# First attention: invert four row sums instead of 128 spread ones, and spread them with four products against the identity

## The edit

DVE's reciprocal reads and writes the four sums of each row, 128 x 4, in place of 128 x 128. PE no longer turns a 128 x 128 tile: for each head one product has that head's column of inverses, repeated 32 times by a stride of zero, as its weights and the identity as its moving operand, and writes 32 partitions of the same place in PSUM. The copy by ACT, the multiplication by DVE and all waits stay as they are.

```
-        g_rsum = sb1("g_rsum", [P, 2, GH, GD])
+        g_rsum = sb1("g_rsum", [P, 2, GH])
...
-                    dve.reciprocal(g_rsum[:, T % 2, :, :], g_sum[:, T % 2, :].unsqueeze(2).to_broadcast([P, GH, GD])
-                                   ).then_inc(a_rsum, 1)
+                    dve.reciprocal(g_rsum[:, T % 2, :], g_sum[:, T % 2, :]).then_inc(a_rsum, 1)
...
                 def o_turn(T):
                     pe.wait_ge(a_rsum, T + 1)
-                    pe.transpose(odd[:, DIM:2 * DIM],
-                                 g_rsum[:, T % 2, :, :].rearrange("p h d -> p (h d)"), ident[:, :]).then_inc(a_oTp, 1)
+                    for h in range(GH):
+                        mm = pe.matmul(odd[GD * h:GD * h + GD, DIM:2 * DIM],
+                                       g_rsum[:, T % 2, h:h + 1].to_broadcast([P, GD]), ident[:, :], start=True, stop=True)
+                    mm.then_inc(a_oTp, 1)
```

## The program it belongs to

```
def _L0_attn_ref(x, norm_w, Wq, Wk, Wv, Wo, gate, log_temperature):
    # D_MODEL = 128, N_HEADS = 4, N_KV_HEADS = 2, HEAD_DIM = 32
    h = _rmsnorm(x, norm_w)
    q, k, v = ...                       # k and v repeated for the pairs of heads
    attn = jnp.einsum('bhqd,bhkd->bhqk', _l2norm(q), _l2norm(k)) * jnp.exp(log_temperature)
    attn = jnp.where(causal, attn, -jnp.inf)
    attn = jax.nn.softmax(attn, axis=-1)
    out = jnp.einsum('bhqk,bhkd->bhqd', attn, v).transpose(0, 2, 1, 3).reshape(B, L, D)
    return x + gate * (out @ Wo)
```

## The kernel as it stood

| what | before |
|---|---|
| time, median of 3 runs | 1806.75 us (1803.77 to 1808.51) |
| the profiled execution: its time, and its span | 1806.08 us, 1804.3 us |
| busy over the whole span | PE 1677.0 us (93%), DVE 1592.7 (88%), POOL 1325.2, ACT 1240.7 |
| `inverse` of the first tile starts / of the last tile starts | 47.0 us / 167.4 us |
| 60 to 90 us, busy of 30 us | DVE 26.55, PE 26.84, ACT 22.59 |
| 90 to 120 us, busy of 30 us | DVE 23.05, PE 24.29, ACT 19.96 |
| 120 to 150 us, busy of 30 us | DVE 27.09, PE 25.72, ACT 23.22 |
| granted clock, 30 to 150 us | 1.00 |

### One profiled run, no edit

The page is one execution under the profiler, slowest core; times in us unless marked ns, Lnnn a source line. Parts: engine busy times, 40 slices in busy tenths (PEclk is TensorE's granted clock), DMA queues, the critical chain, the costliest instruction groups (busy, mean ns, idle before and its releaser), DMA issues. The chain is left out here.

```text
span 1804.3 us, 78858 instructions
## 1 busy us (share of the span) xinstructions
PE 1677.0 (93%) x32896; PEld 1252.0 (69%) x32896; DVE 1592.7 (88%) x2674; ACT 1240.7 (69%) x1928; POOL 1325.2 (73%) x861
## 2 busy tenths in 40 slices
PE   4878689899999999999999999999999999999985
PEld 3555456677777777777777777777777777777764
DVE  3886888899999999999999999999999999999972
ACT  2766566677677776777767777677776777767753
POOL 2311776688787887878878788787887878878760
PEclk9999999999999999999999999999999999999986
DMA  4000122222222121222222222222222222212211
GB/s 134 1 2 1 38 68 62 52 53 67 53 67 66 51 68 44 69 71 52 68 52 54 71 61 68 53 60 55 68 69 55 60 61 55 70 44 54 55 39 49
DMA packets 90313, 101.10 MB, mean 56 GB/s; under 512 B 33426, under 2 KB 48400, under 8 KB 90000
## 3 DMA queue, kind: packets, MB, share of 16 engines
q1 hardware_dynamic: 90256, 100.29, 21.8%
HBM read 20.54 MB, written 1.05 MB: 12 GB/s over the span
## 5 line engine op out<-in xcount | busy, mean ns | idle before, releaser
L983 POOL TENSOR_TENSOR rnorm<-ssm,minus_half 128x16 f32<-128x16 f32 x192 | 600.7, 3136 | 8.5 <-DVE ssm L1280 8.4
L1490 PE MATMUL slot<-wqkv,xsT 128*128 (+1 forms) x1152 | 572.2, 607 | 21.4 <-DVE x L1338 15.6
L976 POOL TENSOR_TENSOR qk<-qk,qk_sin 128x1024 f32<-128x1024 f32 x192 | 454.2, 2366 | 121.4 <-DVE qk_sin L1263 121.4
L1490 PEld LDWEIGHTS slot<-wqkv,xsT 128*128 128x128 f32 x1152 | 194.4, 192 | 135.9 <-issue 100.0
L1289 DVE TENSOR_TENSOR qk<-qk,rnorm 128x1024 f32<-128x1024 f32 x192 | 238.1, 1240 | 45.9 <-POOL rnorm L983 23.8
L1255 DVE TENSOR_TENSOR qk<-slot,rot_l 128x1024 f32<-128x1024 f32 x192 | 233.5, 1216 | 18.1 <-issue 8.6
L1263 DVE TENSOR_TENSOR qk_sin<-slot,rot_l 128x1024 f32<-128x1024 f32 x192 | 233.0, 1214 | 0.0
L1273 DVE TENSOR_REDUCE ss<-squares 128x16 f32<-128x1024 f32 x192 | 227.9, 1187 | 0.0
L1551 PEld LDWEIGHTS slot<-PT,Vw 64*64 64x64 f32 x9216 | 190.1, 136 | 48.2 <-issue 48.1
L1563 PEld LDWEIGHTS slot<-wo,oT 128*128 128x128 f32 x1536 | 188.2, 193 | 46.2 <-issue 37.2
L1029 POOL TENSOR_TENSOR probs<-probs,rtotal 128x512 f32<-128x512 f32 x96 | 100.2, 1044 | 156.3 <-DVE rtotal L1324 156.3
(11 more groups left out here) (150 smaller groups left out, 3248.9 us busy)
## 6 DMA issues: line engine op xcount, KB each, us to landing
Vw<-V SPq DMA_DIRECT2D x384, 128.0 KB, 2.4
Vw<-V SPq DMA_DIRECT2D x384, 64.0 KB, 2.0
wqkv<-in_L_ffn_Wqkv SPq DMA_DIRECT2D x30, 256.0 KB
wo<-in_L_ffn_Wo SPq DMA_DIRECT2D x24, 128.0 KB
xs<-x SPq DMA_DIRECT2D x48, 56.0 KB
w<-in_L_ffn_W SPq DMA_DIRECT2D x6, 341.0 KB, 2.9
wqkv<-in_L_ffn_Wqkv SPq DMA_DIRECT2D x1, 1536.0 KB
qk<-in_L_attn_x SPq DMA_DIRECT2D x4, 256.0 KB, 2.9
```

Of the source, the lines that this page charges most:

```text
L976: pool.tensor_tensor(out=qk[:, b, which, :], in0=qk[:, b, which, :], in1=qk_sin[:, which, :], op=ALU.add).then_inc((uq_done, uk_done)[whic ...
L983: pool.tensor_tensor(out=rnorm[:, b, h], in0=ssm[:, b, h], in1=minus_half[:, h], op=ALU.pow).then_inc((rq_done, rk_done)[which], 1)
L1490: mm = pe.matmul(at[:, BANK * h:BANK * h + BANK], xsT[:, b * P:(b + 1) * P], w, start=True, stop=True)
```

## Forecast, written ahead of the run

DVE and PE were taken as nearly equally full in the first attention: 6.1 us plus about 1, less a quarter, gives 5.5 us; less PE's partly hidden cost, net about 5. Predicted 1801.5 us, 8 in 10 between 1797 and 1806.

## On the chip

Faster: a run takes 0.67% less time than it did.

The changed kernel takes 1794.57 us, median of six runs (1788.55 to 1797.91), against 1806.51 us for the kernel before in six runs: a ratio of 0.9933, 95% interval 0.9913 to 0.9954. It is faster by about 12 us, more than twice the forecast, and outside the forecast range. The profiled execution has a span of 1789.6 us against 1804.3.

A forecast was written before the change was run, and what follows sets the result against it.

The forecast's parts named there:

- the six layers follow unchanged: After the first attention: nothing else moves, so the six layers were given no change in time.
- The direct gain: First attention, DVE: the shorter reciprocal frees 12.2 us, of which 5.5 us was expected back; net about 5 us.
- 0.76 us: First attention, DVE: the least time each tile's reciprocal frees when cut from 128 columns to 128 x 4.
- eight tiles of sixteen: First attention: tiles in stretches where DVE never idles, counted as giving back 0.76 us each, 6.1 us.
- three more: First attention: three tiles with the reciprocal partly exposed, adding about 1 us; the other five counted as hidden.
- a quarter off: First attention: PE, nearly as full as DVE, takes back perhaps a quarter of the gain, leaving 5.5 us.
- The forecast's own example: First attention: reciprocal at 121.42, next row maximum at 122.28; DVE goes straight on, so its time was expected back.
- The cost on PE: First attention: four overlapping products replace one turning; ACT's copy 0.05 us later at most, 0.8 us over sixteen tiles.
- The alternative feared: First attention, PE: stride-zero weights or serial products delay each copy 0.8 us, 12 us in all, 1813 us; slower: chance 0.05.

## Afterwards

### Why the prediction was wrong

**The main cause.** The measured gain of 12 us (ratio 0.9933, 0.9913 to 0.9954) is for the most part not the work of the change in the first attention. The change adds 224 instructions to PE's program, and so moves all of PE's later code against points, about 256 instructions apart, at which PE can stop for nothing the profile shows: for 1.0 to 3.1 us in the traces taken. The stops lie in the first and last steps of the six layers; in the steady steps between them, which a loop runs, none of 0.9 us or more was seen. Where they lie they are on the path, and a lower clock follows some of them. With 224 instructions of useless filler on PE near 17 us and no part of the change the kernel took 1790.5 us against 1807.4 before (ratio 0.9907, 0.9871 to 0.9943); with 256 it took 1806.9 us, no different from before (0.9996, 0.9981 to 1.0011); and the change with 32 more instructions, 256 in all, fell back to 1803.9 us (0.9979, 0.9955 to 1.0004).

**The step that failed: "the six layers follow unchanged".** The forecast looked at the first attention alone and took equal code for equal time: it put the six layers at nothing. They run in 48 steps, counted from 0. In the traces the steady steps do take the same (1355.2 us and 1355.4 us for 42 steps), but the way from the end of the first attention to step 4 went from 200.4 to 196.0 us, and the last two steps with the closing from 77.3 to 69.2 us. That is 12.4 us of the 14.7 us between the two traces. It was the missing term. The page showed the program's length and the trace showed PE idle with "issue" (nothing that the profile shows) as the reason, 1.72 and 1.66 us in step 46; the forecast didn't ask what these waits were tied to. With PE's later code back in its place, the change with 32 instructions of filler took 1803.9 us, inside the forecast range of 1797 to 1806 us.

**Waits or clock.** Both take part. Step 46, the last but one, in the kernel before, with the short reciprocal alone (PE's code as before), and in the changed kernel; behind the busy times stands the granted clock:

```profile
1726.96:1762.82 35.86, 28.71 (x639) 24.32 (x638) 21.18 (x39) 17.81 (x26) 15.91 (x12) 0.81 0.19 46
...
1726.30:1758.90 32.60, 25.18 (x638) 21.77 (x638) 21.18 (x40) 17.80 (x26) 15.89 (x12) 0.95 0.21 51
...
1720.39:1751.80 31.41, 25.37 (x638) 21.55 (x638) 21.18 (x39) 17.80 (x26) 15.90 (x12) 0.95 0.22 53
```

The last two had the same clock over the step, 0.95, and differ by 1.2 us; the two stops took 3.50 us in the one (1.72 and 1.78) and 2.13 us in the other (1.10 and 1.03). So the place of the stops cost 1.2 us in this step by itself. The kernel before had its stops at the same lines as with the short reciprocal alone and took 3.3 us more, at clock 0.81: half speed (0.53) behind the first stop, where the other trace has 1.00.

Over whole runs the clock isn't the main part. At a mean granted clock of 0.978 to 0.979 the kernel before took 1807.8 to 1812.1 us in five runs, and the changed kernel 1794.7 to 1797.9 us in three: at equal clock most of the 12 us is still there. Why the stops are shorter at one place than at the other stays open.

Where such stops come from is a reading, not a measurement. By the Trainium skill, "Runtime: NRT & Kernel Launch", section "Instruction fetch mechanics", an engine's program is streamed in by its own DMA queue in blocks of 16 KiB, 256 instructions. The distance of 252 to 254 visible instructions between waits, and the return of the old time with 256 added, agree with that. The same section calls the cost of crossing a block boundary mostly hidden. If the stops are such crossings, that held here in the steady steps, but not in the first and last ones, where PE stood for 1.0 to 3.1 us, and there the measurement decides.

**The direct gain was half of the forecast, by the traces.** The forecast took 0.76 us as regained wherever the reciprocal stood in a stretch in which DVE never idled, eight tiles of sixteen, and with 1 us from three more and a quarter off came to 5.5 us on DVE (three quarters of 7.1 make 5.3). DVE did lose what was forecast, 12.4 us (15.1 to 2.7), but the first attention ended only 2.4 us earlier (its last `residual` started at 168.58 in place of 171.01), and with the short reciprocal alone, PE still turning its tile, 2.5 us earlier (168.51). The times of the runs are less sharp: 4.3 us for the short reciprocal alone (1803.1 against 1807.4, interval 1 to 8) and 3.0 us for the change with 32 instructions of filler. PE was ready only just before DVE was: DVE's wait for the scores ahead of the row maximum grew from 17.1 us to 24.7 us over the first attention, so 7.6 of the 12.4 us turned into waiting. The forecast's own example shows it: the reciprocal at 121.42, from which DVE went straight on, came 2.48 us earlier in the changed kernel (118.94), and so did the next tile's (129.53, then 127.05), so this tile gave nothing. Another tile of the kind, before, without idle time of DVE:

```profile
79.22 0.94 DVE L605 RECIPROCAL g_rsum<-g_sum 128x128 f32<-128x128 f32 x1
80.10 0.96 DVE L588 TENSOR_REDUCE g_nmax<-slot 128x1 f32<-128x768 f32 x1
```

and after, the wait for PE stands there in full:

```profile
77.48 0.17 DVE L605 RECIPROCAL g_rsum<-g_sum 128x4 f32<-128x4 f32 x1
78.36 0.96 DVE L588 TENSOR_REDUCE g_nmax<-slot 128x1 f32<-128x768 f32 x1 [0.71 <-PE slot L709]
```

Both instructions come 1.74 us earlier than before, a shift made by earlier tiles; this tile adds nothing. Going on without idling proves that an engine was busy, not that its input had been waiting.

**The cost on PE held beside the short reciprocal.** The forecast said that four products of 32 weights overlap and cost next to nothing, at most 0.8 us, in place of one turning. With the short reciprocal they do: the last `residual` starts at 168.58 us with the four products (168.67 in the trace with 32 instructions of filler) and at 168.51 us with the old turning. With the long reciprocal it started 1.7 us later with the four products than with the turning (172.67 against 171.01), twice the bound. The alternative feared, that weights read with a stride of zero or products run one after another would cost 12 us, did not come; the product records take 274 ns, no more than others of their form (277 to 280 ns).

**What stays open.** Why the first attention ended 1.7 us later with the four products and the long reciprocal. That may be the four products behind a late reciprocal. The lower clock of that trace between 60 and 165 us (0.98) hardly explains it: with 56 products of filler the clock there was 0.98 too, and the last `residual` started at 171.03 us, as before. Other paddings than 0, 224 and 256 instructions weren't tried, so the best place isn't known.

### What to carry to other kernels

Before a small change in time is put down to what the change does, find where in the two traces the time went: here the code that was touched gave 2.4 us and the untouched code 12.3 us. If PE's program changed in length, time the old kernel with as much harmless filler, placed in a wait; here 224 instructions of it gave 17 us, no less than the change, and 256 gave nothing. An engine that never idles behind an instruction is not thereby the late one: ask how far ahead of it its input was ready, and expect only that much back.

### What the runs showed of the hardware

- PE stopped, for nothing that the profile shows, at points about 256 instructions apart in the first and last steps of the six layers: 1.72 and 1.66 us in one of the last steps, 126 product records with a weight load each apart; the longest stop of that trace was 3.07 us, in the first steps. In the steady steps, which a loop runs, none reached 0.9 us. Adding 256 instructions near 17 us, 1.7 ms earlier, left those stops on the same lines (1.72 and 1.78 us) and the time the same within 0.2%; adding 224 moved them by 14 product records, shortened them to 1.0 to 1.1 us and took 17 us off.
- The lower clock behind such a stop doesn't come in every trace with it: over the 8 us behind it the granted clock was 0.53 in the kernel before and 1.00 with the short reciprocal alone, with the stops on the same lines. Runs of one kernel differed by up to 17 us (1792.99 to 1810.17), so medians of several runs are needed for a difference of 12 us.
- A reciprocal of 128 x 4 took 167 ns, of 128 x 128 943 ns.
